# A state space stage: the short convolution moved from TensorE's weights to ScalarE and VectorE

**Trace summary.** How to read it: one execution, slowest core, us unless ns; L and a number is a source line. 1 busy time by engine, 2 the same in 40 slices (tenths; PEclk the granted TensorE clock), 3 DMA queues, 4 the chain that set the end, 5 groups by cost and what they waited for, 6 DMA issues and landing times. The chain is left out here.

```text
span 1949.5 us, 40246 instructions
## 1 busy us (share of the span) xinstructions
PE 1717.1 (88%) x14320; PEld 1274.0 (65%) x14320; DVE 1093.5 (56%) x3448; ACT 935.6 (48%) x1918; POOL 847.5 (43%) x1225
## 2 busy tenths in 40 slices
PE   7999999999988799999998339995577993997998
PEld 4777777777766577777777328874455662675676
DVE  5767676766737566666664303335693334344776
ACT  4667666666634444444443013433661343664343
POOL 2444444444434544444444357745464454024222
PEclk9999999999988899999999569997786995998999
DMA  8000000000021000000000122322300221000000
GB/s 312 2 1 1 1 1 2 1 1 2 1 84 54 1 2 2 2 2 3 2 2 2 20 71 76 95 71 64 120 2 16 70 61 53 1 1 1 7 17 22
DMA packets 58346, 60.82 MB, mean 31 GB/s; under 512 B 21057, under 2 KB 52066, under 8 KB 57074
## 3 DMA queue, kind: packets, MB, share of 16 engines
q1 hardware_dynamic: 50242, 41.52, 7.2%
q0 software_dynamic: 6912, 14.27, 2.2%
q10 hardware_dynamic: 1008, 2.56, 0.3%
HBM read 41.97 MB, written 24.34 MB: 34 GB/s over the span
## 5 line engine op out<-in xcount | busy, mean ns | idle before, releaser
L1813 DVE CUSTOM_DVE_ANT_0 att_E<-att_S,later_keys 128x128 f32<-128x128 f32 (+1 forms) x512 | 152.4, 354 | 150.2 <-PE att_S L1714 150.2
L1885 ACT ACTIVATE att_E<-att_E,att_mx 128x128 f32<-128x128 f32 (+1 forms) x512 | 191.0, 443 | 54.1 <-DVE att_mx L1813 54.1
L1926 POOL TENSOR_TENSOR att_E<-att_E,att_rec 128x256 f32<-128x256 f32 x128 | 78.5, 613 | 313.3 <-DVE att_rec L1841 313.3
L1470 DVE TENSOR_TENSOR ffn_H<-ffn_up_ps,ffn_G 128x704 f32<-128x704 f32 (+1 forms) x76 | 60.5, 797 | 214.8 <-ACT ffn_G L1349 207.1
L1561 POOL DMA_INDIRECT back<-ffn_YS,ffn_XG x120 | 116.3, 969 | 113.7 <-DVE ffn_YS L1485 90.3
L1279 PE MATMUL ffn_up_ps<-w_f_up,ffn_XGT 128*128 x400 | 141.8, 494 | 4.2 <-DVE ffn_H L1470 2.9
L1349 ACT ACTIVATE ffn_G<-ffn_up_ps 128x704 f32<-128x704 f32 (+1 forms) x76 | 51.9, 683 | 188.6 <-PE ffn_up_ps L1279 188.6
L1878 ACT ACTIVATE att_PT<-att_T 128x768 f32<-128x768 f32 x128 | 103.8, 811 | 69.6 <-PE att_T L1700 67.7
L1927 POOL TENSOR_TENSOR att_E<-att_E,att_rec 128x512 f32<-128x512 f32 x128 | 133.2, 1040 | 0.0
L2146 DVE TENSOR_TENSOR att_QK<-att_pj,w_a_qk_bias 128x512 f32<-128x512 f32 x128 | 88.5, 692 | 73.5 <-PE att_pj L2089 69.5
L2222 POOL TENSOR_TENSOR att_E<-att_E,att_mx 128x512 f32<-128x512 f32 x64 | 66.8, 1044 | 136.8 <-DVE att_mx L2131 136.8
(11 more groups left out here) (354 smaller groups left out, 4181.0 us busy)
## 6 DMA issues: line engine op xcount, KB each, us to landing
ffn_XG<-rows SPq DMA_DIRECT2D x120, 65.0 KB, 2.0
ffn_XS<-back SPq DMA_DIRECT2D x24, 256.0 KB, 5.0
rows<-in_f_pad SPq DMA_DIRECT2D x1, 5200.0 KB, 30.7
w_f_up<-in_f_up SPq DMA_DIRECT2D x1, 2816.0 KB, 12.5
rows<-in_f_pad SPq DMA_DIRECT2D x1, 2600.0 KB, 37.8
w_f_up<-in_f_up SPq DMA_DIRECT2D x1, 2304.0 KB, 9.0
x_tok<-in_x_tok SPq DMA_DIRECT2D x1, 2048.0 KB, 15.4
out_x<-ffn_XN SPq DMA_DIRECT2D x8, 256.0 KB, 2.3
```

The costliest lines, as they stand in the source:

```text
L1813: nc.vector.tensor_tensor_reduce(E[:, g % NE, h, cols], S[:, h, cols], hidden, 1.0, 3e38, ALU.add, ALU.min, mx[:, g % 2, h, q:q + 1]).then ...
L1885: ex = nc.scalar.activation(e, e, ACT.Exp, bias=mx[:, g % 2, h, q:q + 1], scale=-1.0)
```

**Old kernel.**

| | us |
|---|---|
| time, median of 3 runs | 1953.98 (1953.61 to 1958.87) |
| the profiled execution's own time | 1951.35 |
| its span | 1949.5 |
| TensorE busy in the span | 1717.1 (88%) |
| VectorE busy in the span | 1093.5 (56%) |
| ScalarE busy in the span | 935.6 (48%) |
| state space stage, first instruction | 1649.3 |
| start of the eight `pre`: first, second | 1667.29, 1682.52 |
| start of the eight `pre`: last | 1774.34 |
| `pre`, VectorE, one | 0.749 |
| `Bb`, VectorE, one | 0.692 |
| scans, VectorE, one pair | 0.691 + 0.666 |
| `R`, statistics, VectorE, one pair | 0.67 + 0.87 + 0.38 |
| `YZ`, VectorE, one | 1.226 |
| table load, ScalarE, one (four in a pair) | 1.283 |

**Reference program.**

```python
xz = x @ in_proj_w.T
x_in, z = jnp.split(xz, 2, axis=-1)
xc = jnp.transpose(x_in, (0, 2, 1))
xc = jax.lax.conv_general_dilated(xc, conv_w, window_strides=(1,), padding=[(D_CONV - 1, 0)], ...,
                                  feature_group_count=D_INNER)      # causal, 4 taps, one channel at a time
xc = xc + conv_b[None, :, None]
xc = jnp.transpose(xc, (0, 2, 1))
ssm = xc @ x_proj_w.T
dt_r, Bm, _Cm = jnp.split(ssm, [DT_RANK, DT_RANK + D_STATE], axis=-1)
delta = jnp.clip(jax.nn.softplus(dt_r @ dt_proj_w.T + dt_proj_b), 0.001, 0.1)
A = -jnp.exp(A_log)
A_bar = jnp.exp(delta * A)
B_bar = (A_bar - 1.0) / A_safe * Bm
h = A_bar * h + B_bar                      # a scan over the steps of a sequence
y = hs @ C_proj_w.T + xc * D
out = y * jax.nn.silu(z) @ out_proj_w.T    # then the residual and the layer norm
```

**Patch.** The input projection of the inner channels becomes plain, as that of `z` already is: one matmul of 512 columns per half of the channels, into a PSUM bank of its own. ScalarE's copy to `XC` multiplies by the last tap and adds the bias. VectorE adds the other three taps: each takes the projection in PSUM shifted by 1, 2 or 3 columns within both sequences, times the tap, plus `XC`, in place, and each waits for the one before it. In VectorE's order the three additions of the first half stand between `pre` and `delta`, those of the second half between the scans and the residual. The weights with taps, their product before the loop and their constant (`s_conv`) are gone; the taps themselves (`s_taps`) are a small table.

```diff
-        w_tap = m.sb("w_tap", [P, DC, DI])
...
-            pe.wait_ge(taps_ready, 1)
-
-            def convolve(i):
-                if due(count := i - 1):
-                    pe.wait_ge(xc_ready, count)
-                x0, b = i * NS, i % 2
-                for c in range(H2):
-                    for shift in range(DC):
-                        mm = nc.tensor.matmul(xc_ps[:, b, c * NS + shift:(c + 1) * NS],
-                                              w_tap[:, DC - 1 - shift, c * P:(c + 1) * P], xT_in[:, x0:x0 + NS - shift],
-                                              start=(shift == 0 and c == 0), stop=(shift == DC - 1), skip_group_check=True)
-                mm.then_inc(conv_done, 1)
+            def project(n, c):
+                if due(count := n):
+                    pe.wait_ge(xc_ready[c], count)
+                nc.tensor.matmul(xc_ps[:, c, :], w["in"][:, c * P:(c + 1) * P], xT_in[:, n * W2:(n + 1) * W2], start=True, stop=True)\
+                  .then_inc(conv_done, 1)
...
-                    convolve(2 * n)
+                    project(n, 0)
...
-                    pe.wait_ge(xc_ready, 2 * i + 2)
+                    pe.wait_ge(xc_ready[0], i + 1)
+                    pe.wait_ge(xc_ready[1], i + 1)
...
-                    convolve(2 * n + 1)
+                    project(n, 1)
...
-            def convolved(i):
-                s, q = i % 2, i // 2 % 3
-                act_eng.wait_ge(conv_done, i + 1)
-                if due(count := i // 2 - 2):
+            def projected(n, c):
+                act_eng.wait_ge(conv_done, 2 * n + c + 1)
+                if due(count := n - 2):
                     act_eng.wait_ge(yy_ready, count * H2)
-                for c in range(H2):
-                    cp = nc.scalar.activation(XC[:, q, c, s * NS:(s + 1) * NS], xc_ps[:, s, c * NS:(c + 1) * NS], ACT.Identity,
-                                              bias=w["conv_b"][:, c:c + 1])
-                cp.then_inc(xc_ready, 1)
+                nc.scalar.activation(XC[:, n % 3, c, :], xc_ps[:, c, :], ACT.Identity, bias=w["conv_b"][:, c:c + 1],
+                                     scale=w["taps"][:, c, DC - 1:DC]).then_inc(first_tap[c], 1)
...
-            w_in = w["in"][:, 0:DI].rearrange("p (t d) -> p t d", t=1).to_broadcast([P, DC, DI])
-            nc.vector.tensor_tensor(w_tap[:, :, :], w_in, w["conv"][:, :, :], ALU.mult).then_inc(taps_ready, 1)
...
+            def other_taps(n, c):
+                dve.wait_ge(first_tap[c], n + 1)
+                for shift in range(1, DC):
+                    y = XC[:, n % 3, c, :].rearrange("p (s j) -> p s j", s=2)[:, :, shift:NS]
+                    x = xc_ps[:, c, :].rearrange("p (s j) -> p s j", s=2)[:, :, 0:NS - shift]
+                    tap = nc.vector.scalar_tensor_tensor(out=y, in0=x, scalar=w["taps"][:, c, DC - 1 - shift:DC - shift], in1=y,
+                                                         op0=ALU.mult, op1=ALU.add)
+                    if shift < DC - 1:
+                        taps[0] += 1
+                        tap.then_inc(tap_done, 1)
+                        dve.wait_ge(tap_done, taps[0])
+                tap.then_inc(xc_ready[c], 1)
...
                     nc.vector.tensor_scalar(pre[:, :], dl[:, :], w["dt_b"][:, 0:1], 1.0, ALU.add, ALU.min).then_inc(pre_ready, 1)
+                if n < NPAIR:
+                    other_taps(n, 0)
...
                       .then_inc(hs_ready, 1)
+                if n < NPAIR:
+                    other_taps(n, 1)
                 if 0 <= n - 3 < NPAIR:
                     residual(dve, n - 3)
```

More of the change, by code:

```diff
@@ L2528, in state_space_layer @@
         fold_ready = m.sem("fold_ready")
-        taps_ready = m.sem("taps_ready")
         z_done = m.sem("z_done")
@@ L2535, in state_space_layer @@
         conv_done = m.sem("conv_done")
-        xc_ready = m.sem("xc_ready")
+        first_tap = [m.sem(f"first_tap_{c}") for c in range(H2)]
+        tap_done = m.sem("tap_done")
+        xc_ready = [m.sem(f"xc_ready_{c}") for c in range(H2)]
         dl_done = m.sem("dl_done")
@@ L2641, in _ @@
             nc.scalar.activation(Acol[:, 0:1], w["A_log"][:, :], ACT.Exp).then_inc(a_exp, 1)
-            def convolved(i):
-                s, q = i % 2, i // 2 % 3
-                act_eng.wait_ge(conv_done, i + 1)
-                if due(count := i // 2 - 2):
+            def projected(n, c):
+                act_eng.wait_ge(conv_done, 2 * n + c + 1)
+                if due(count := n - 2):
                     act_eng.wait_ge(yy_ready, count * H2)
-                for c in range(H2):
-                    cp = nc.scalar.activation(XC[:, q, c, s * NS:(s + 1) * NS], xc_ps[:, s, c * NS:(c + 1) * NS], ACT.Identity,
-                                              bias=w["conv_b"][:, c:c + 1])
-                cp.then_inc(xc_ready, 1)
+                nc.scalar.activation(XC[:, n % 3, c, :], xc_ps[:, c, :], ACT.Identity, bias=w["conv_b"][:, c:c + 1],
+                                     scale=w["taps"][:, c, DC - 1:DC]).then_inc(first_tap[c], 1)
             for n in range(NPAIR + 4):
                 if n < NPAIR:
-                    convolved(2 * n)
+                    projected(n, 0)
                 if 0 <= n - 1 < NPAIR:
@@ L2676, in _ @@
                 if n < NPAIR:
-                    convolved(2 * n + 1)
+                    projected(n, 1)
                 if n < NPAIR:
@@ L2721, in _ @@
             nc.vector.reciprocal(Acol[:, 5:6], Acol[:, 4:5]).then_inc(a_ready, 1)
+            taps = [0]
+            def other_taps(n, c):
[10 more added lines that the diff above has]
+                tap.then_inc(xc_ready[c], 1)
             for n in range(NPAIR + 3):
@@ L2793 @@
     "ffn2": [("f2_gate", [P, 8]), ("f2_up", [P, 18 * 256]), ("f2_down", [P, 18, P])],
-    "ssm": [("s_in", [P, 512]), ("s_conv", [P, 4, 256]), ("s_conv_b", [P, 2]), ("s_x_dt", [16, 256]), ("s_dt", [16, P]),
+    "ssm": [("s_in", [P, 512]), ("s_taps", [P, 2, 4]), ("s_conv_b", [P, 2]), ("s_x_dt", [16, 256]), ("s_dt", [16, P]),
             ("s_x_B", [P, 2, P]), ("s_dt_b", [P, 1]), ("s_A_log", [P, 1]), ("s_D", [P, 2]), ("s_C", [P, 256]), ("s_out", [P, 2, P])],
@@ L2928, in lay_out @@
     a["s_in"] = i["L3_attn_in_proj_w"].T
-    a["s_conv"] = np.tile(i["L3_attn_conv_w"].reshape(256, 4).T[None], (P, 1, 1))
+    a["s_taps"] = i["L3_attn_conv_w"].reshape(2, P, 4).transpose(1, 0, 2)
     a["s_conv_b"] = i["L3_attn_conv_b"].reshape(2, P).T
```

**Estimate beforehand.** TensorE bounds the stage before the change, VectorE's loop after it. Gains of 5.3 us in seven periods and about 6 in the filling sum to 11 us, less 1.5 for the clock: 1944.5 us, range 1939 to 1952.

**Effect.** Change in run time: -0.62%.

The kernel takes 1943.20 us (median of five runs, 1942.73 to 1946.56) against 1953.98 before. The ratio to before is 0.9938 with a 95% interval of 0.9916 to 0.9960, about 12 us less (8 to 16); the two medians are 10.8 us apart. The time lies inside the forecast range of 1939 to 1952, 1.3 us from the forecast time.

What follows compares the result with a forecast made beforehand.

Steps and rivals of the forecast that it cites:

- 2 against 32: TensorE, per pair: 2 plain projections of 0.86 us each replace 32 convolution matmuls, work falling from 16.05 to about 10.9 us.
- forecast sum of 11 us: State space stage: gain of 5.3 us over seven periods plus about 6 us in the filling, before the clock deduction.
- 5.3 us for the periods: First `pre` to the last: seven periods take 101.7 us against 107.0 measured before.
- 6 us for the filling: Before the first `pre`: four projections, one scaled copy and six additions replace two convolutions; `pre` moves from 1667.29 to near 1661.
- 1.5 us for the clock: Deduction because new gaps in TensorE's work may lower its clock now and then, partly taken up by delta matmuls' slack.
- three additions ahead of `delta`: VectorE, first half: they fit into the 6.0 us wait between `pre` and `Bb`, at about 0.78 us each.
- those behind the scans: VectorE, the other three additions: they lie behind the scans and add 2.33 us to its loop.
- steady period was forecast at 15.1 us: VectorE's loop: 6.0 + `Bb` and scans 2.0 + taps 2.33 + residual and statistics 1.96 + `yy` 1.52 + `YZ` 1.25.
- first two periods were forecast at 13.1 us each: First two pairs: VectorE's loop sets the period there too, shorter than 15.1 us because they have no residual.
- way to a slower kernel: Gaps of about 4 us hold TensorE's clock near 0.65, 17 us a pair, end near 1962 us; slower 0.09.
- the four of the forecast: Filling before the first `pre`: four projections at TensorE's low clock, as part of what replaces two convolutions.

**Why the prediction was right, and where it missed.**

The main cause: before the change TensorE was the limit of the state space stage, and the change puts 2 projections, 1.7 us of TensorE, in place of the 16 shifted matmuls of each pair, 6.9 us. (The trace counts each of these matmuls twice, so 4 and 32. The forecast set 2 against 32, two ways of counting in one sentence; its microseconds were right.) Issuing each of the new projections four times, which gives TensorE its old load and leaves all else changed, brought the period back to 16.05 us, the first `pre` back to 17.9 us after the stage's start, and the kernel to 1955.66 us, beside 1952.96 for the kernel before. After the change the steady period of 14.58 us is VectorE's loop: its instructions in their order, with the wait for ScalarE's chain between `pre` and `Bb` in it. The stage became 11.3 us shorter: 7.3 us in the filling before the first `pre` and 4.6 us in the seven periods, with 0.6 us given back in the drain, the stretch behind the last `pre`.

**The forecast sum of 11 us held, in part by errors that cancel.** It had 5.3 us for the periods and 6 us for the filling, less 1.5 us for the clock, so 9.5 us in all; the profiled stage gave 4.6 and 7.3, less 0.6 in the drain, which the sum did not have. Within the periods the steady ones were put 2.6 us too high and the first two 3.3 us too low. That the time came within 1.3 us of the forecast is partly luck.

**The three additions ahead of `delta` were said to be free, those behind the scans to be paid.** Right in the steady part: with the three ahead of `delta` left out the period stayed at 14.57 us, with the other three left out it fell from 14.58 to 12.65. In the sum they stood at 2.33 us; their step in the trace is 2.20, and leaving them out saved 1.93, as TensorE's chain from the scans to the delta matmuls then took over.

**The steady period was forecast at 15.1 us and is 14.58.** The terms were instruction times plus a little; on VectorE instructions that do not wait for each other begin before the one ahead has ended. Two `yy` take 1.41 us to the next step, not 1.52, and `YZ` 1.14, not 1.25, although one `YZ` is shown with 1.23 to 1.24. The additions were put at 2.33 and took 2.20. Over the five periods the forecast was 2.6 us too high for it.

**The first two periods were forecast at 13.1 us each and took 15.15 and 14.35.** This is the step that failed: it took VectorE's loop for the limit there too. In the first, TensorE stood 2.94 us for the scans, the two `y` matmuls after it took 3.78 us at a granted clock of 0.50, not 1.98, and the delta matmuls came late, so that `pre` waited 1.27 us for them; the second went the same way, with 3.67 us. With matmuls of no use put into these two pauses `y` took 1.98 us and both periods 12.69 us. The Trainium skill, "TensorE: Matmul & The Clock Gate", section "What's actually happening", says that the array's clock has two levels, 1.2 and 2.4 GHz, and falls to the lower one when it idles. The trace agrees: 3.78 us is near twice 1.98, and the granted clock of that stretch is 0.50.

**The way to a slower kernel was the clock.** It was feared to be near 0.65 in every pair. In the first two pairs the windows show 0.80 and 0.82, in the steady part 0.89 to 1.00, and there its fall costs nothing: the `y` matmuls of one pair took 2.83 us after a pause of 2.51 us, and the period stayed at 14.58, because VectorE has 4.1 us of additions and residual to do before it needs `y`. The 1.5 us taken off for the clock was too little for the first two pairs (29.50 us together, 4.1 above twice 12.69) and not needed for the steady periods. In the drain the mean clock was 0.75, where it was 0.86 before, and the pause ahead of the last `y` 5.65 us, not 4.26; the drain took 0.62 us more. It was 26.1 to 26.3 us in each of the five kernels that were profiled with plain projections in all pairs, and 25.35 in the one whose last six pairs TensorE convolves, so it goes with the change; no run shows by which step.

**The filling was forecast at 6 us and gave 7.27.** TensorE starts the stage at the low clock (0.72 over the first 9.6 us of convolution before the change), and there 9.8 us of convolution became 3.8 us of projections; the next convolution, 3.4 us, became one projection of about 1 us. Three projections run before the first `pre`, not the four of the forecast.

**ScalarE's table loads.** The 6.0 us from `pre` to `Bb`, the room in which three additions are free, hold two loads of 1.283 us each. The Trainium skill, "ScalarE: Activation LUTs", section "What ACT_TABLE_LOAD costs", puts a switch at about 1283 ns of load and 1380 ns of drain. The load agrees. No such drain is in this trace: one exponential starts at 1721.00 and takes 0.63 us, the load follows at 1721.64 and the logarithm at 1722.94, so this switch costs 1.3 us.

**What stays open.** The next stage took 151.56 us after the change and 149.61 before, with a mean clock of 0.56 against 0.70 in its first 16 us. With TensorE's old load put back it took 151.51, and with only the first two pairs changed, so that the stage ends as before the change, 153.00. So it goes neither with TensorE's load nor with the way the stage ends. The profiled execution of the kernel before had a mean granted clock of 0.931, above each of the 26 executions of it that were timed beside the experiments (0.923 to 0.930). That points to the one execution; with one trace of that kernel it is not settled.

**What to carry to other kernels.**

Work taken from the limiting engine is worth what the next engine's order leaves of it, so look at where it lands: three additions inside a wait for another engine were free in the steady part, the same three behind the scans cost 1.93 us a pair. Price a stage's filling, its steady part and its last period apart: here the filling gave more than seven periods, and the last period, which had no convolution before, grew by 1.8 us. Where the relieved engine is TensorE, look at the pauses that it gains: where the rest has slack they cost nothing, in the first two periods they cost 4 us.

**What the runs showed of the hardware.**

A pause of TensorE does not lower its clock by its length alone. After the change one pause of 2.50 us was followed by `y` matmuls of 1.99 us, the next, of 2.51 us, by 2.83 us, and a later one of 2.51 us again by 1.98 us:

```profile
1713.68 1.99 PE L2579 MATMUL ssm_y_ps<-ssm_hs,w_s_C 128*128 128x512 f32 x4 [2.50 <-DVE ssm_hs L2767]
...
1757.43 1.98 PE L2579 MATMUL ssm_y_ps<-ssm_hs,w_s_C 128*128 128x512 f32 x4 [2.51 <-DVE ssm_hs L2767]
```

Those of 1.72 and 1.93 us were followed by 1.98 us. After a first pause of 2.94 us `y` took 3.78 us in the kernel after, 2.75 us with the additions ahead of `delta` left out, and 3.30 us with only the first two pairs changed.

The rise of the clock at the start of the next stage moved by microseconds from one kernel to another. Windows of its first 16 us, of the kernel before and of that after:

```profile
1799.89:1815.89 16.00, 10.78 (x43) 7.69 (x44) 11.30 (x33) 5.68 (x8) 6.54 (x5) 0.70 0.01 2
```

```profile
1790.14:1806.14 16.00, 10.77 (x32) 7.36 (x32) 10.29 (x31) 5.08 (x7) 6.54 (x5) 0.56 0.00 0
```

The work is the same and the clock is 0.70 and 0.56; it was 0.50 in the kernel with only the first two pairs changed, and 0.56 with each projection issued four times. The eight windows of 16 us behind them are at 1.00 in both kernels. Such a difference, 2 us, is a fifth of what this change gives, and a comparison of two spans would have counted it against the change.
